# A graph layer and a mixture of experts: gate products between turned pairs, another bank for prefix sums, eight output buffers

### What is the reference?

```python
# stage one: a graph convolution whose mean over the nodes sets coefficients per channel
theta = relu(mean(gcn_conv(layernorm(x), edges, W1, b1), axis=0))
theta = 2 * sigmoid(theta @ W2 + b2) - 1
coefs = theta.reshape(256, 4) * [1, 1, .5, .5] + [1, 0, 0, 0]
x = x + max(xn * coefs[:, 0:2] + coefs[:, 2:4])        # xn = layernorm(x), maximum of the two
# stage two: two of 16 experts for each row
xn = layernorm(x)
vals, idx = top_k(xn @ gate_w + gate_b, 2)
moe = sum_k softmax(vals)[k] * (relu(xn @ w1[idx_k] + b1[idx_k]) @ w2[idx_k] + b2[idx_k])
x = x + layernorm(xn + moe) * gamma + beta
```

### What does the change do?

1. **Edges.** The cast into `g16` moves from DVE to ACT (`cast`), for group g behind the ReLU of slot 4g + 5. 28 of the 49 normalisation passes on ACT move ahead of the root of the degrees, the others follow one to each fourth slot. Reciprocal and product of the layer norm move into DVE's histogram loop (behind groups 20 and 21).
2. **Routing.** `gate` works by pair and stands on PE between the turned pairs; the prefix sums go to columns 256 to 383 of bank 5 (`AT`), the fourth tile of `TB`. So `prefix` waits for the added rows and the last read prefix, `back` for the read prefix, and tile 1's first product too. Chunks of a group of five or seven are 2 + 3 and 3 + 4, not 3 + 2 and 4 + 3. `SOON_G` is 4.
3. **Tiles.** Eight output buffers in place of four, twelve columns of home rows; `Z1` and `Z3` move over the coefficient weights to make room. All sends follow all scatters. Pad rows are spread over six tiles.
4. Semaphores that nobody waited for are gone.

```diff
-    _m = _n if _n <= 4 else -(-_n // 2)
-    for _j in range(0, _n, _m):
+    for _j, _m in ((0, _n),) if _n <= 4 else ((0, _n // 2), (_n // 2, _n - _n // 2)):
...
-XBUFS, OBUFS = 4, 4
-SOON, SOON_G = 10, 5
+XBUFS, OBUFS, HBUFS = 4, 8, 12
+SOON, SOON_G = 10, 4
...
+        AT = PS[:, 5, 2 * P:3 * P]
...
                 for j in range(DG[NDG - 1][1]):
                     scatter(NDG - 1, j)
-                    if j >= 2:
-                        send(sent)
-                        sent += 1
...
                 act.activation(sd[:, :], lnsq[:, :], ACT.Sqrt).then_inc(sd_ready, 1)
+                act.wait_ge(norm_ready, 1)
+                EARLY_X = 28
+                for t in range(EARLY_X):
+                    normalise_x(t)
                 act.wait_ge(deg_ready, 1)
...
+                def cast(g):
+                    u = g % 2
+                    act.wait_ge(masked_free, 4 * g + 4)
+                    if g >= 2:
+                        act.wait_ge(weighted_ready, g - 1)
+                    act.activation(g16[:, u], PS[:, B_G + u, 0:2 * GC].rearrange("p (c k) -> p k c", k=2), ACT.Copy
+                                   ).then_inc(g_copied, 1)
...
-                    while normalised < NT and normalised * (NSLOT - 8) < (n - 3) * NT:
+                    if n >= 5 and n % 4 == 1:
+                        cast(n // 4 - 1)
+                    elif normalised < NT and n % 4 == 3:
+                        normalise_x(normalised)
...
-                    if t < 4:
+                    if t < 6:
                         act.wait_ge(pads_ready, 1)
                         act.wait_ge(zrows_set, 3)
-                        pad_row(act, 8 + 2 * t)
-                        pad_row(act, 9 + 2 * t)
+                        pad_row(act, 8 + t)
+                        if t < 2:
+                            pad_row(act, 14 + t)
...
                 def back(q):
                     g, j0, n = CH[q]
                     pe.wait_ge(maxed, q + 1)
                     if q >= 1:
                         pe.wait_ge(x_added, q)
+                    if issued[0]:
+                        pe.wait_ge(prefix_read, issued[0])
...
+                def gate(g, b):
                     t, n = DG[g]
-                    pe.wait_ge(turned2_read, T2[g + 1])
+                    pe.wait_ge(turned2_read, T2[g] + b + 1)
+                    if b == 0 and g >= 1:
                         pe.wait_ge(logits_read, g)
-                        pe.wait_ge(prefix_read, g)
...
                 def prefix(g):
                     pe.wait_ge(counted, g + 1)
+                    pe.wait_ge(x_added, GCH[min(g + 1, NDG - 1)][-1] + 1)
+                    if g >= 1:
+                        pe.wait_ge(prefix_read, g)
...
-                turn2(0)
+                turn2(0, 0)
+                turn2(0, 1)
+                gate(0, 0)
                 back(GCH[1][1])
-                gate(0)
+                gate(0, 1)
                 turn1(GCH[2][1])
                 prefix(0)
                 back(GCH[2][0])
                 turn1(GCH[3][0])
-                turn2(1)
+                turn2(1, 0)
+                turn2(1, 1)
+                gate(1, 0)
+                turn2(1, 2)
+                gate(1, 1)
                 back(GCH[2][1])
-                gate(1)
+                gate(1, 2)
                 turn1(GCH[3][1])
                 for g in range(2, NDG):
...
-                    turn2(g, 0, 2)
+                    turn2(g, 0)
+                    turn2(g, 1)
                     prefix(g - 1)
-                    turn2(g, 2, 4)
+                    gate(g, 0)
+                    turn2(g, 2)
+                    gate(g, 1)
+                    turn2(g, 3)
+                    gate(g, 2)
                     if g + 1 < NDG:
                         back(GCH[g + 1][1])
-                    gate(g)
+                    gate(g, 3)
...
                     if t >= XBUFS:
                         dve.wait_ge(kept_ready, t - XBUFS + 1)
-                        dve.wait_ge(o_sent[(t - XBUFS) % OBUFS], 16 * ((t - XBUFS) // OBUFS + 1))
+                    if t >= HBUFS:
+                        dve.wait_ge(o_sent[(t - HBUFS) % OBUFS], 16 * ((t - HBUFS) // OBUFS + 1))
```

More of the change, by code:

```diff
@@ L212, in build @@
         weight = take([XBUFS], fp32)
-        home = take([XBUFS], i32)
+        home = take([HBUFS], i32)
         assert at[0] <= RB
@@ L216, in build @@
         O3 = [take([C], fp32) for _ in range(OBUFS - 1)] + [O_last]
-        Z1 = take([2, C], fp32)
-        Z3 = take([2, C], fp32)
         assert at[0] <= D_AT + 4 * (XNBUFS * GT * XW + GT * 2 * P)
@@ L246, in build @@
         gb1_col = sb("gb1_col", [HID, 1], fp32)
-        gW2_sb = sb("gW2_sb", [HID, 4 * C], fp32)
+        gW2_all = sb("gW2_all", [P, 4 * C], fp32)
+        gW2_sb = gW2_all[0:HID, :]
+        take, at = carve(gW2_all, 0)
+        Z1 = take([2, C], fp32)
+        Z3 = take([2, C], fp32)
+        assert at[0] <= 4 * C * 4
         gb2_col = sb("gb2_col", [P, 2, 4], fp32)
@@ L602, in add_beta @@
                     pool.wait_ge(beta_added, t + 1)
-                for t in range(sent, MT):
+                for t in range(MT):
                     if 12 <= t < 12 + NT:
@@ L689, in _ @@
                 sp.wait_ge(pads_ready, 1)
-                for e in range(4):
+                for e in range(2):
                     pad_row(sp, e)
@@ L817, in _, with normalise_x @@
                 act.activation(sd[:, :], lnsq[:, :], ACT.Sqrt).then_inc(sd_ready, 1)
+                act.wait_ge(norm_ready, 1)
+                def normalise_x(t):
+                    act.activation(XH[:, t, :], XH[:, t, :], ACT.Identity, bias=nmr[:, t:t + 1],
+                                   scale=rstd[:, t:t + 1]).then_inc(xhat_ready, 1)
+                EARLY_X = 28
+                for t in range(EARLY_X):
+                    normalise_x(t)
                 act.wait_ge(deg_ready, 1)
@@ L839, in _ @@
                         act.activation(dis[:, :], PS[:, B_DIS, LOD:LOD + NT], ACT.Copy).then_inc(dis_copied, 1)
-                    while normalised < NT and normalised * (NSLOT - 8) < (n - 3) * NT:
-                        t = normalised
-                        act.activation(XH[:, t, :], XH[:, t, :], ACT.Identity, bias=nmr[:, t:t + 1],
-                                       scale=rstd[:, t:t + 1]).then_inc(xhat_ready, 1)
+                    if n >= 5 and n % 4 == 1:
+                        cast(n // 4 - 1)
+                    elif normalised < NT and n % 4 == 3:
+                        normalise_x(normalised)
                         normalised += 1
+                cast(NG - 1)
                 assert normalised == NT
@@ L1117, in _ @@
                 turn1(1)
+                issued = [0]
                 def back(q):
@@ L1164, in prefix @@
                     last.then_inc(prefixed, 1)
+                    issued[0] = g + 1
                 back(0)
@@ L1301, in _ @@
                         nc.vector.tensor_scalar(hi_i, src_i, LO_BITS, None, ALU.logical_shift_right).then_inc(src_ints, 1)
-                dve.wait_ge(sq_done, 1)
-                nc.vector.tensor_scalar(lnsq[:, :], lnsq[:, :], 1.0 / C, EPS, ALU.mult, ALU.add).then_inc(var_ready, 1)
+                    if g == 20:
+                        dve.wait_ge(sq_done, 1)
+                        nc.vector.tensor_scalar(lnsq[:, :], lnsq[:, :], 1.0 / C, EPS, ALU.mult, ALU.add).then_inc(var_ready, 1)
+                    if g == 21:
+                        dve.wait_ge(sd_ready, 1)
+                        link(nc.vector.reciprocal(rstd[:, :], sd[:, :]))
+                        nc.vector.tensor_tensor(nmr[:, :], nmean[:, :], rstd[:, :], ALU.mult).then_inc(norm_ready, 1)
                 dve.wait_ge(deg_free, NG)
@@ L1574, in home_of @@
                     dve.wait_ge(first_ready, t + 1)
[L1575 removed]
+                    nc.vector.tensor_scalar(home[:, h:h + 1], X3[:, b, C + 4:C + 5], first[:, b:b + 1], trash[:, t:t + 1],
                                             ALU.subtract, ALU.min).then_inc(home_ready, 1)
```

81 lines of the change are left out of this document (36 added, 45 removed).

### What does the profiler show before the change?

How to read it: one execution, slowest core, us unless ns; L and a number is a source line. 1 busy time by engine, 2 the same in 40 slices (tenths; PEclk the granted TensorE clock), 3 DMA queues, 4 the chain that set the end, 5 groups by cost and what they waited for, 6 DMA issues and landing times.

```text
span 928.0 us, 21948 instructions
## 1 busy us (share of the span) xinstructions
PE 770.7 (83%) x6539; PEld 673.4 (73%) x6539; DVE 675.1 (73%) x1856; ACT 460.1 (50%) x1161; POOL 273.9 (30%) x309
## 2 busy tenths in 40 slices
PE   3554988787866787676999999999999999997882
PEld 3454455555545786565899999999999999996771
DVE  6999899999927677854666666666666666664597
ACT  6980887787726657333333334433344333443253
POOL 9300000000001467777334444444322222222000
PEclk9999699999986667559899999999999999999896
DMA  9831444456155354269766666676766666662984
GB/s 275 233 116 35 129 162 144 143 163 196 59 182 171 100 171 137 104 228 288 207 215 215 214 211 212 210 214 215 213 213 207 211 216 213 212 211 64 380 313 135
DMA packets 88003, 174.88 MB, mean 188 GB/s; under 512 B 13067, under 2 KB 57022, under 8 KB 84796
## 3 DMA queue, kind: packets, MB, share of 16 engines
q1 hardware_dynamic: 74600, 143.83, 49.4%
q0 software_dynamic: 10512, 27.88, 8.5%
q10 hardware_dynamic: 2776, 1.77, 0.9%
HBM read 136.24 MB, written 37.20 MB: 187 GB/s over the span
## 4 chain that ended last, share of the span: by engine, by line
PE 54%; DVE 24%; issue 10%; POOL 7%; DMA 2%; ACT 2%; SPq 0%; DVEq 0%; POOLq 0%; ACTq 0%
PE PS L1224 21%; PE PS L1235 21%; DVE W L1288 10%; POOL xs L575 7%; DVE W L1315 3%; DVE W L1356 3%; PE PS L1212 3%; PE PS L1150 2%; PE PS L1265 2%; DVE W L1657 1%; DVE W L1664 1%; PE PS L1126 1%; DVE W L1634 1%; DMA ys<-W,R 1%; PE PS L1004 1%
## 5 line engine op out<-in xcount | busy, mean ns | idle before, releaser
L1224 PEld LDWEIGHTS PS<-R,W 128*128 128x128 f32 x1808 | 221.2, 193 | 7.6 <-ACT R L926 1.7
L1235 PE MATMUL PS<-W,R 128*128 x904 | 216.1, 382 | 9.9 <-DVE W L1603 8.3
L1224 PE MATMUL PS<-R,W 128*128 128x128 f32 x1808 | 222.0, 276 | 1.0 <-ACT R L926 1.0
L582 POOL DMA_INDIRECT ys<-W,R x113 | 109.8, 972 | 267.2 <-DVE W L1603 261.8
L1235 PEld LDWEIGHTS PS<-W,R 128*128 128x128 f32 x904 | 165.1, 193 | 28.9 <-issue 11.0
L926 ACT ACTIVATE R<-PS 128x256 f32<-128x256 f32 x113 | 43.6, 386 | 264.6 <-PE PS L1212 262.3
L1288 DVE TENSOR_TENSOR W<-R,W 128x3136 bf16<-128x3136 bf16 (+1 forms) x104 | 157.0, 1565 | 0.7 <-PE PS L1020 0.5
L1562 DVE TENSOR_SCALAR R<-PS,b1T 128x128 f32<-128x128 f32 x226 | 69.3, 349 | 113.8 <-PE PS L1224 109.5
L832 ACT ACTIVATE W<-PS 128x1024 f16<-128x1024 f32 x104 | 105.5, 1020 | 34.3 <-PE PS L1040 33.0
L575 POOL DMA_INDIRECT xs<-W,slot_i x98 | 98.0, 1000 | 80.0 <-DVE slot_i L1454 51.3
L1040 PE MATMUL PS<-W,table 114*128 114x512 f16 x208 | 68.4, 414 | 24.1 <-DVE W L1315 23.6
(11 more groups left out here) (249 smaller groups left out, 1117.0 us busy)
## 6 DMA issues: line engine op xcount, KB each, us to landing
W<-in_L_ffn_w SPq DMA_DIRECT2D x129, 512.0 KB, 3.7
W<-key_rows SPq DMA_DIRECT2D x26, 784.0 KB
R<-xs SPq DMA_DIRECT2D x113, 130.5 KB, 2.6
W<-ys SPq DMA_DIRECT2D x4, 2048.0 KB, 13.7
XH<-in_x SPq DMA_DIRECT2D x6, 896.0 KB, 11.8
out<-W SPq DMA_DIRECT2D x4, 1024.0 KB, 5.1
W<-in_x SPq DMA_DIRECT2D x4, 896.0 KB, 5.8
W<-key_rows SPq DMA_DIRECT2D x52, 64.0 KB
```

The lines of the kernel that those rows point to most:

```text
L582: nc.gpsimd.indirect_dma_start(out=ys[:, :], out_offset=bass.IndirectOffsetOnAxis(ap=home[:, b:b + 1], axis=0), in_=O3[o], in_offset=None) ...
L1224: last = nc.tensor.matmul(PS[:, 2 + 2 * u + j // 2, (j % 2) * P:(j % 2 + 1) * P], W1S[b][:, k, j * P:(j + 1) * P], XT3[:, u, k, :], start= ...
L1235: last = nc.tensor.matmul(PS[:, 6, 0:C], HT3[:, u, j, :], wt2(e * W2COLS, j), start=(j == 0), stop=(j == 3))
```

### What were the times without the change?

| | |
|---|---|
| runs | 928.9, 929.2, 932.2 us; median 929.2 |
| profiled execution | 929.78 us, its span 928.0 us |
| granted PE clock, mean | 0.911 |
| busy: PE, DVE, ACT, POOL | 83%, 73%, 50%, 30% |
| chain that ended last | PE 54%, DVE 24%, issue 10%, POOL 7%, DMA 2%, ACT 2% |
| its longest lines | L1224 21%, L1235 21%, L1288 10%, L575 7% |
| POOL's scatters (L575) | 98 of about 1.0 us, 4 waits of 51.3 us in all for slots |

### Faster or slower?

The kernel now needs 1.4% less time.

The changed kernel took 917.4 us (median of 915.6, 916.3, 918.5 and 918.5), the kernel before, beside it on the same chip, 930.3 (928.9 to 932.2). The ratio is 0.986, with a 95% interval of 0.983 to 0.989: faster by some 13 us, where 9.1 were forecast. The profiled execution is the quickest of the four: 915.6 us, span 913.8, 14.2 less than the span before.

A forecast was written before the change was run, and what follows sets the result against it. DVE bounded the edge stage, no engine filled routing (PE led), PE bounded the steady tiles. Edges -2.3, degrees +0.3, routing +1.7, start of tiles -8.8: -9.1 from 929.8 gave 920.7 us, range 917 to 925.

The forecast's parts named there:

- quick rival: Routing: products run at the upper clock level, cycle falls to 15.5 us, tile 10's load then caps; 914 us, chance 0.23.
- edges and coefficients: Edge and degree stages: 23 x 0.20 us of casts saved, 2.3 charged for first rounds (-2.3); +0.3 for the variance step.
- routing, first back to last prefix sum: Routing's new order on PE: parts summed to +0.4 us, group-by-group schedule gave +1.7, which was taken; ordinary cycle 17.3.
- last prefix sum to tile 5: Between routing and steady tiles: more output buffers and home columns remove a wait on tile 0's send, -8.8 us.
- tiles 5 to 10: Steady tiles keep 3.75 us; tile 10's load behind the last scatter allows 453.6, against 457.1 by PE's pace.
- The two parts of the term: Ahead of the steady tiles: PE's 6.95 us stand and 1.87 for a lower-level product both go, 8.8 us.
- one ReLU later: Edge stage: ACT's cast comes one ReLU later, values 5.2 us after the compare, not 4.3; 943 us, chance 0.06.
- the early groups: Routing, groups 0 to 2: six product blocks move ahead of a back, 10.0 us, less six copy waits of 0.78: +5.3.
- the four cycles up to the last group: Routing: two ordinary groups at +0.6 us each; the early pick, one group earlier, hidden by products, -3.1.
- the end: Routing's last two groups: gate ends sooner behind its last copy, -3.6 us; earlier route net of slower cycle, 0.6.
- Slow routing: Routing: 3.7 us PE idle each cycle keeps the clock at its lower level, cycle 19.1; 928 us, chance 0.22.
- The early pick that starts the tiles before routing ends: Routing to tiles: the early pick lets tiles start before routing ends, meeting the same cap, 914 us; chance 0.04.

The follow-up runs named there:

- the pick in three parts: Changed kernel with the pick of the early tiles cut in three parts, done where VectorE waits anyway: 916.8 us, ratio 0.9839 to the kernel before.
- the later pick: Changed kernel with the early tiles picked one group later, as before (`SOON_G` 5, not 4): 916.9 us, ratio 0.9844 to the kernel before.
- ten-tile kernels: Kernels with ten early tiles, as in the changed kernel (917.4 us), not the twelve of later runs.
- two edits: Changed kernel with the pick in three parts (0.9839) and another order in TensorE's routing loop (0.9825); both together 916.4 us, 0.9855.
- that move: Twelve early tiles instead of ten in the changed kernel: alone 916.7 us, 0.9859; with the pick in three parts 910.0 us, 0.9794.

### Why was the prediction right, and where not?

The forecast of 920.7 was 3.3 us too high, in the right direction and inside its own range of 917 to 925. That it is inside is in part luck: 917.4 is 0.4 us from the edge and as near to the 914 of the quick rival as to 920.7, the two profiled executions differ by 5.1 us more than the sum, and within the routing term two errors of 6.2 and 3.0 us went against each other. Its steps, from the two profiled executions (us off the span):

| step | forecast | measured |
|---|---|---|
| edges and coefficients | -2.0 | -3.8 |
| routing, first back to last prefix sum | +1.7 | -2.6 |
| last prefix sum to tile 5 | -8.8 | -9.3 |
| tiles 5 to 10 | 0 | +1.1 |
| the rest | 0 | +0.4 |
| sum | -9.1 | -14.2 |

The profiled execution is 1.8 us under its median; by the ratios some 12.6 of the 14.2 are the kernel's.

**Output buffers: right, with its size.** The two parts of the term (6.95 and 1.87) went as priced, and undoing them brought 9.1 us back at tile 5. What I had noted as close, tile 10 behind the last scatter, lies behind the 0.7 us lost at that tile at most (the 0.4 at tile 8 stay unexplained), and it was the cap of everything tried afterwards. I put tile 10's earliest first product at 453.6, from a last scatter at 445, 3.4 us to land and 5.2 from load to product. It came at 449.80, and two errors stand in that: the last scatter started at 434.3, since POOL had its unbroken row of them from 347.02 and not from 351.81 us and was not held by a send, and the load was issued 9.5 us after it, not 3.4. I had taken the median landing where the last one counts: 7.43 us in the chain of the kernel with the pick in three parts, and the earlier trace rows has 8.6 as its longest.

**Edges: the term was mis-sized.** I kept 0.20 us of each cast where the whole 0.26 stayed off (25 rounds, 6.5 us, less one wait of 0.20 at 236.38), and charged the first rounds 2.3 where 1.9 was lost at the first product and 1.4 in the next two rounds. That is -3.1 at the last product. The other 1.3 wasn't in the sum, and is partly luck: the last scatter products ran at the upper level, as in eight of eleven traces. The rival "one ReLU later" didn't occur; ScalarE's cast ended before VectorE asked, though only just (at 121.03 for the product at 121.08). The 28 normalisation passes cost nothing: they took 13.88 us in one row, and the root of the degrees was due just behind them.

**Routing: the step that failed.** By its parts, measured on TensorE (before, after): the early groups, from the first back to the second back of group 3, 41.8, 40.9 us, where I had +5.3; the four cycles up to the last group 69.1, 70.2, where I had +1.2 - 3.1; the end 22.3, 19.6, where I had -3.6 + 0.6. The first is the error: I priced six product blocks moved ahead of a back at the lower level, 10.0 us in all, and they took 6.6, the first 1.72 and the other five 0.96 to 1.04. That is 3.4 of the 6.2 us; for the rest I had the blocks lengthen the path one for one, and TensorE's waits in this stretch became 1.5 us shorter. (My parts added up to +0.4; for the +1.7 taken no part is named, and no run shows one.) In the ordinary cycle three blocks at 0.96 take 2.1 off TensorE's sum of 18.1, which gives 16.0, and the cycle measured is 15.9. So close a match is partly luck: the back of four tiles took 0.9 and not 1.9, the first turns 3.0 and not 2.4, the pairs 2.3 and not 1.9. From the end of the second back to the next back it is 4.66 us where I had 4.5, with 4.15 of it a wait, so the shape of the cycle was right; its price hung on the clock. I had named this case (quick routing, cycle 15.5, chance 0.23), and it half came true: quick cycles and a last prefix sum at 405.6, but not 914, because of the second error. Even so the ordinary cycle is only 0.6 to 0.8 us under those of before (16.5 and 16.7). The pick was to be hidden by products (2.7 us); it cost 5.0 (20.9 less 15.9; 3.9 before), since the products were done by 362.7 and only VectorE could release the next back. The run with the pick in three parts took the 5 us out.

**The rivals.** Slow routing (928): the clock did stay at the lower level after the pick's wait, but only for the last two groups (0.50 from 366 to 407); it was low at the start of routing too (0.57 from 275 to 298, 0.65 before). The waits of 4.26 and 6.52 us had products at the lower level behind them (3.78 us for 1.89), and the six transposes behind each wait of 4.15 in routing took 1.54 us. Shorter waits don't settle it: behind one of 1.41 the six took 0.88 (at 307.26), and behind one of 1.40 at the same place in the kernel with the pick in three parts 1.54 (at 307.19). The Trainium skill, TensorE: Matmul & The Clock Gate, section "HAM oscillation — how this bites in real kernels", says that idle gaps of the engine throttle it anew and that a loop can pay this each time round. The traces agree for the waits of 4.15. But the clock was back for the product blocks (0.96) in each of these groups, so each round paid for its transposes and first turns only, and I had reckoned the slow case with the pairs and the backs of the whole cycle. The early pick that starts the tiles before routing ends (914) is out: the first product still follows the last prefix sum (407.19 behind 406.2), and with the later pick the time is the same within the intervals.

**Open.** What the order by pairs earns by itself: undone it is 2 us slower on the median, inside the intervals, and its one trace is the quickest of the ten-tile kernels. So it is open too how much of the routing's 2.6 us between the two traces is the kernel's: the same routing took 133.1 us in one trace (the cast back on VectorE). The ordering, the own bank of the prefix sums and the split of the chunks weren't told apart. And why some executions of one kernel are granted 0.911 and others 0.923 isn't known; no long execution of the changed kernel was profiled. The traces of its variants show two places where it is lost, the last scatter products of the edge stage (2.05 or 3.02 to 3.59 us) and routing.

### What carries over to other kernels?

Price each removed wait together with the next thing that is late: here two edits worth some 2 and 4 us alone, at the edge of what can be told, were worth nothing together until the load behind the last scatter was moved, and then the smaller one and that move gave 6.5. Where an engine runs between two clock levels, price the same block at both; a single row of before can be off by a factor of two. A transfer that others wait for is priced by how the last one lands, not by the median. A long run of tiny instructions on the engine that sets the cycle is best cut up and put in front of waits that the engine has anyway.

### What did the runs show of the hardware?

- A wait of TensorE of 4.3 us among steady tiles cost 6.2: behind it eight products took 3.78 us and not 1.89, as they did behind waits of 6.5, 3.5 and 2.55 us. Waits of 0.2 to 0.7 us had no such price.
- One kernel, on one chip, in the same session: 915.4 to 922.1 us, in step with the mean granted clock (0.923 to 0.911). That is more than most single parts of this change are worth.
- A cast of 128 x 64 values takes 0.22 us on ScalarE as on VectorE.
- POOL's scatters come 1.27 us apart once none waits for slots, whatever the order upstream: in the eleven kernels or repeats with eight buffers the last of the 98 started 136.1 to 139.8 us after the first, though routing lasted 125 to 133 us. In the kernel with the pick in three parts the last one took 7.43 us to land, where the median of the kernel before is 3.4.
